# Attention with 72 passes: which engine makes the upper part of y's second half, and when

## The diff under test

The upper part of the second half of the next unit's y (512 columns, PSUM to fp16) leaves ScalarE's tile 1 and is made by VectorE in its tile 2, directly ahead of the lower part. The first half was made by VectorE before as well; its helper gets the half as an argument.

```diff
@@ ScalarE, unit @@
                     if t == 0 and not first:
                         take_sum(v - 1, 0)
-                    if t == 1 and not last:
-                        take_y(v + 1, 1)
                     if t == 4 and not first:
@@ VectorE @@
-            def take_y_high(v):
+            def take_y_high(v, cc):
-                dve.wait_ge(s("y"), 2 * v + 1)
+                dve.wait_ge(s("y"), 2 * v + cc + 1)
                 if not isinstance(v, int) or v >= 2:
                     dve.wait_ge(s("scores"), 8 * (v - 1) + 1)
                 nc.vector.nop(nofuse=True)
-                nc.vector.tensor_copy(at(y_hi, v % 2, slice(0, HALF)), ps[:, 7, :]).then_inc(s("y_hi"), 1)
+                nc.vector.tensor_copy(at(y_hi, v % 2, slice(cc * HALF, cc * HALF + HALF)), ps[:, 7, :]).then_inc(s("y_hi"), 1)
@@ VectorE, unit @@
                     if t == 2 and not last:
+                        take_y_high(v + 1, 1)
                         take_y_low(v + 1, 1)
                     if t == 2 and not first:
                         invert(v - 1, 1)
...
                     if t == 7 and not last and not nearly:
-                        take_y_high(v + 2)
+                        take_y_high(v + 2, 0)
                         take_y_low(v + 2, 0)
```

More of the change, by code:

```diff
@@ L1473, in _ @@
             x_parts(1)
-            take_y_high(0)
+            take_y_high(0, 0)
             take_y_low(0, 0)
@@ L1478, in _ @@
             x_parts(3)
-            take_y_high(1)
+            take_y_high(1, 0)
             take_y_low(1, 0)
```

## The computation

```python
def gat_layer(x, graph, W, b):          # x: (8, 1024, 64), graph: (1024, 1024)
    h = x @ W
    s = jnp.einsum('bnd,bmd->bnm', h, h) * graph
    s = jnp.where(s == 0.0, NEG_INF, s)
    a = jax.nn.softmax(s, axis=2)
    return jnp.einsum('bnm,bmd->bnd', a, h) + b
```

## Where the time went without the edit

| | before |
|---|---|
| time, median of 3 (lowest to highest) | 2087.68 us (2087.19 to 2088.44) |
| time of the profiled execution, and its span | 2086.42 us, 2084.2 us |
| busy share PE, VectorE (DVE), ScalarE (ACT), GpSimd (POOL) | 88%, 75%, 71%, 68% |
| busy in the 300 us from 1000 us on: PE, DVE, ACT, POOL | 285.72, 230.63, 245.38, 221.56 us |
| the same stretch, granted clock of TensorE | 0.99 |
| y_lo<-ps,y_hi (L1420), VectorE, 144 times | 99.2 us busy, mean 689 ns |

### Its profile

The page is one execution under the profiler, slowest core; times in us unless marked ns, Lnnn a source line. Parts: engine busy times, 40 slices in busy tenths (PEclk is TensorE's granted clock), DMA queues, the critical chain, the costliest instruction groups (busy, mean ns, idle before and its releaser), DMA issues.

```text
span 2084.2 us, 40382 instructions
## 1 busy us (share of the span) xinstructions
PE 1843.5 (88%) x10446; PEld 982.9 (47%) x10446; DVE 1569.8 (75%) x2831; ACT 1490.0 (71%) x2262; POOL 1419.4 (68%) x964
## 2 busy tenths in 40 slices
PE   7887666289999999999999999999999999999994
PEld 4443222145554554555555455545545545554552
DVE  4558997777776786777687678777768777786876
ACT  3214444278887887888788788878878887887883
POOL 0117998238876876878677687867867777786782
PEclk9989998689999999999999999999999999999997
DMA  8000000044544544554454455545446454454653
GB/s 222 21 0 1 0 0 1 11 81 86 108 88 82 108 94 81 95 106 87 79 112 84 81 105 96 97 84 101 90 78 114 84 106 86 88 109 78 98 98 65
DMA packets 635432, 167.00 MB, mean 80 GB/s; under 512 B 631920, under 2 KB 633200, under 8 KB 635376
## 3 DMA queue, kind: packets, MB, share of 16 engines
q1 hardware_dynamic: 629824, 165.10, 41.8%
q10 hardware_dynamic: 5552, 1.20, 0.4%
HBM read 13.13 MB, written 2.10 MB: 7 GB/s over the span
## 4 chain that ended last, share of the span: by engine, by line
PE 73%; issue 9%; DVE 5%; ACT 5%; POOL 4%; SPq 1%; DMA 1%; ACTq 0%; DVEq 0%; POOLq 0%
PE ps L828 20%; PE ps L841 13%; PE ps L858 12%; PE ps L863 11%; PE ps L880 4%; ACT probs L454 3%; PE ps L899 3%; PE ps L640 2%; POOL adjT L1585 2%; POOL tmp_d L1581 2%; PE ps L870 2%; PE ps L888 1%; PE ps L889 1%; PE ps L704 1%; PE ps L623 1%
## 5 line engine op out<-in xcount | busy, mean ns | idle before, releaser
L1374 DVE CUSTOM_DVE_ANT_0 masked<-ps,adj_mask,cur_scale 128x1024 f32<-128x1024 f32 x576 | 738.9, 1283 | 233.1 <-PE ps L828 144.6
L1630 POOL TENSOR_TENSOR d_lo<-probs,d_hi 128x1024 f16<-128x1024 f32 x288 | 616.8, 2142 | 77.0 <-ACT d_hi L463 76.3
L1622 POOL TENSOR_SCALAR zm<-zc 128x512 f32<-128x512 f32 x142 | 272.7, 1921 | 312.3 <-ACT zc L491 266.9
L841 PE MATMUL ps<-ident,probs 128*128 128x128 f32 x2304 | 309.2, 278 | 70.2 <-ACT probs L454 55.1
L828 PE MATMUL ps<-ax,y_hi 128*128 (+1 forms) x1152 | 348.4, 384 | 3.0 <-DVE neg_max L1374 1.9
L828 PE MATMUL ps<-ax,y_lo 128*128 (+1 forms) x1152 | 344.2, 381 | 0.0
L454 ACT ACTIVATE probs<-masked,neg_max 128x1024 f32<-128x1024 f32 x288 | 327.9, 1139 | 19.3 <-DVE inverse L1391 19.1
L841 PEld LDWEIGHTS ps<-ident,probs 128*128 128x128 f32 x2304 | 268.9, 143 | 149.9 <-issue 88.6
L454 ACT ACTIVATE probs<-masked,shift 128x1024 f32<-128x1024 f32 x288 | 329.0, 1142 | 2.6 <-DVE shift L1378 0.2
L463 ACT ACTIVATE d_hi<-probs 128x1024 f16<-128x1024 f32 x288 | 304.2, 1056 | 20.5 <-ACT probs L454 0.4
L863 PE MATMUL ps<-pt,xs 128*64 128x256 f32 x2304 | 279.4, 385 | 0.5 <-DVE osum L1399 0.5
(11 more groups left out here) (258 smaller groups left out, 2398.7 us busy)
## 6 DMA issues: line engine op xcount, KB each, us to landing
pt_hi<-d_hi SPq DMA_TRANSPOSE x288, 3.3
pt_lo<-d_lo SPq DMA_TRANSPOSE x288, 3.3
adjT<-in_adjT SPq DMA_DIRECT2D x8, 512.0 KB, 7.7
tmp_d<-in_adj SPq DMA_DIRECT2D x8, 512.0 KB, 3.9
x_nat<-in_x SPq DMA_DIRECT2D x8, 256.0 KB, 7.9
out<-x SPq DMA_DIRECT2D x4, 512.0 KB, 4.5
mask_t<-in_HT SPq DMA_DIRECT2D x2, 256.0 KB, 4.5
w_all<-in_WhT ACTq DMA_DIRECT2D x2, 256.0 KB, 6.1
```

The lines of the kernel that those rows point to most:

```text
L841: last = nc.tensor.transpose(ps[:, 4 + m // 4, m % 4 * P:m % 4 * P + P], probs[:, t % 4, m * P:m * P + P], ident[:])
L1374: nc.vector.tensor_tensor_reduce(out=masked[:, t % 2, :], in0=ps[:, 2 * (t % 2):2 * (t % 2) + 2, :].rearrange("p a b -> p (a b)"), in1=adj ...
L1622: g.tensor_scalar(zm[:], zc[:, cc, :], 0.0, -0.99, ALU.min, ALU.mult).then_inc(s("zm"), 1)
L1630: g.tensor_tensor(d_lo[:, t, :], probs[:, t, :], d_hi[:, t, :], ALU.subtract).then_inc(s("d_lo"), 1)
```

## On the chip

Run time stayed within half a per cent, down by 0.44%.

The changed kernel takes 2078.26 us (median of 5, 2076.28 to 2079.62); the kernel before takes 2087.48 us beside it (median of 5). The ratio is 0.9956, with a 95% interval of 0.9943 to 0.9970: 9.2 us, or 0.44%, faster.

What follows compares the result with a forecast made beforehand. TensorE was taken to set the pace, waiting in plain units for tile 4's exponential. 62 plain units by 0.22 us (13.6 us) plus perhaps 2 us from output units and nothing from h_batch units gave 2072 us, range 2062 to 2081 us.

Steps and rivals of the forecast that it cites:

- TensorE's wait for the exponential is where the time lies: Plain units, before tile 4: TensorE waits for that tile's exponential on ScalarE, 51.3 us in 62 waits.
- The reciprocal takes over as what holds the exponential: Tile 4's exponential: held by VectorE's reciprocal, now also behind y_hi; it starts 0.26 us after the reciprocal's start.
- the 0.72 us from y_hi to y_lo: VectorE's tile 2: y_hi with its hand-over to y_lo delays the reciprocal by about 0.72 us.
- the 0.22 us saved in each unit: Plain unit: tile 4's exponential moves from 1206.14 to about 1205.92, 0.22 us earlier rather than 0.5.
- The sum: Whole kernel: 13.6 us from plain units and perhaps 2 us from output units, some 16 us, giving 2072 us.
- The first term: Plain units: 62 of them by 0.22 us each, 13.6 us saved.
- the second term: Output units: a little more slack than plain units, giving perhaps 2 us.
- The seven units with h_batch give nothing: Units with h_batch: no gain; tile 4's exponential already waited 2.35 us for the reciprocal, TensorE busy with other work.
- VectorE's longer work costs nothing through its later masks: VectorE's longer tile 2 is paid from its idle time before tile 6's mask, so TensorE keeps the gain.
- The full relief as 0.5 us a unit: ScalarE without y_hi's copy: tile 4's exponential up to 0.5 us earlier; if the reciprocal did not hold it, about 2055 us.

## Looking back

### Why the prediction was right in its mechanism and too large in its sum

**The main cause of the outcome.** The kernel became 9.2 us faster (2087.48 to 2078.26 us) because TensorE waits once in each plain unit for the exponential of tile 4 on ScalarE, and ScalarE comes to it sooner without the copy of y_hi. It gained no more because that exponential also waits for VectorE's reciprocal, which the change put behind that same copy. With the reciprocal moved ahead of y_hi and y_lo and nothing else changed, the kernel took 2060.97 us, 17.3 us less (14.4 us of it by the lengths of the units whose clock did not differ); with the copy left out on both engines it took 2062.36 us. The kernel before took 2087.51 us beside these two.

**TensorE's wait for the exponential is where the time lies: right.** The prediction named TensorE's wait for the exponential of tile 4, 51.3 us in all, as the place of the gain. After, that wait is 40.7 us, and in the 47 plain units with a loop's register the unit got shorter by what the exponential came sooner: 0.11 and 0.12 us. The Trainium skill (Perfetto Trace Analysis, Optimization Strategy) advises finding the gaps on the engine that one optimizes for, then the semaphore update that ends them, and making that dependency start sooner. The trace agrees: TensorE was 88% busy, and 0.12 us sooner at this one gap was worth 0.11 us of the unit.

**The reciprocal takes over as what holds the exponential: right, and shown.** The trace has the exponential 0.26 us after the reciprocal's start in these 47 units, as forecast, and ScalarE idle ahead of it. Moving the reciprocal first took the changed kernel from 2078.26 to 2060.97 us and did nothing in the one before (2087.36 against 2087.51 us).

**The step that failed: the 0.72 us from y_hi to y_lo, and with it the 0.22 us saved in each unit.** The prediction had the reciprocal come 0.72 us later, which left 0.22 us of gain in a plain unit. That 0.72 us was read from one unit of the kernel before, in which both operations have fixed addresses. In 47 of the 71 units that make a second half the address comes from a loop's register, and there y_lo starts 0.81 us after y_hi (0.80 to 0.82) instead of 0.72 (0.72 to 0.73). The reciprocal's start moved by 0.82 us and not by 0.72, and what was left of the gain was 0.11 us in those 47 units instead of 0.22. Their trace rows tell the two forms apart, here one unit of each in the timeline of the changed kernel:

```profile
663.28 0.69 DVE L1412 CAST y_hi<-ps 128x512 f16<-128x512 f32 x1
664.00 0.69 DVE L1418 TENSOR_TENSOR y_lo<-ps,y_hi 128x512 f16<-128x512 f32 x1
...
684.42 0.68 DVE L1412 CAST y_hi<-ps 128x512 f32 x1
685.23 0.69 DVE L1418 TENSOR_TENSOR y_lo<-ps,y_hi 128x512 f32 x1
```

The first pair has its types printed in full, the second doesn't: its output is addressed by a register. The view of that line shows, over the whole changed kernel, a register operation on VectorE's queue for each of the 94 y_lo of that form (both halves), with its lengths in ns:

```profile
L1418 DVE TENSOR_TENSOR y_lo<-ps,y_hi x144: 690/691/692, 417.6 to 2003.7; 128x512 f32 x94, 128x512 f16<-128x512 f32 x50
L1418 DVEq ALU_OP  x94: 40/40/40, 462.5 to 1816.7; - x94
```

That the register operations take the 0.09 us is argued from the exact match of the counts and not isolated; this one lasts 0.04 us by itself, and the 94 copies of y_hi of that form have one of 0.12 to 0.15 us each.

**The sum.** Measured unit by unit between the two traces, the 47 units gained 0.11 us each, 5.3 us; the nine other plain units of the attention, with fixed addresses, 0.20 us each as a rule (0.12 us in two), 1.6 us; the output units 0.20 us each, one 0.48 us, and the one with more TensorE work 0.30 us longer, 1.2 us. That is 8.1 us of the 9.2 us between the medians; the rest is not placed. The prediction had 13.6 us for 62 plain units and 2 us for the output units. The first term was mis-sized by the 0.1 us above, some 5 us in the 47 units. It was also miscounted: the attention has 56 plain units that wait so, and the 62 waits of the view had six output units in them, which the second term counts again; six units by 0.22 us are 1.3 us. The second term was somewhat too large by itself: in the output units the exponential came 0.35 us sooner but the unit got only 0.20 us shorter, and why is open. With the first term put right the sum is some 9 us. The measured 2078.26 us lay in the stated 2062 to 2081 us near its upper end: the width of the range took up a miss of 6 us that no step had foreseen.

**The seven units with h_batch give nothing: right.** There the exponential of tile 4 starts 10.96 us into the unit instead of 10.23 us, later by the copy's 0.73 us, and the length of the unit is the same (29.98 us in both traces at the full granted clock), since TensorE has other work behind it.

**VectorE's longer work costs nothing through its later masks: right.** The prediction had the copy paid out of VectorE's idle time. The mask of tile 5 starts 0.63 us later than before the change (7.18 against 6.55 us into the unit). With the copy made on VectorE as well as on ScalarE the kernel took 2089.84 us, within the interval of no change (1.0008, 0.9998 to 1.0018).

**The full relief as 0.5 us a unit: too large.** The prediction put the time without the reciprocal's hold at about 2055 us. With the reciprocal first it was 2060.97 us, and a plain unit got 0.37 us shorter (21.34 to 20.97). The exponential of tile 2 started 2.91 us into the unit with ScalarE's copy ahead of it and 2.53 us without, only 0.38 us sooner: VectorE's shift for it (the small operation that makes the exponential's bias) was over at 2.36 us, while ScalarE, by its 0.96 us from a split to the next exponential, would have come to it at 2.29 us. In two plain units of the kernel with the reciprocal first the trace names the shift as what ended 0.15 us of ScalarE's idle time ahead of this exponential. No run took the shift away.

### What to carry to other kernels

When an operation is taken off the engine that the bottleneck waits for, look at what else the awaited operation needs, and whether the receiving engine's order puts the moved operation ahead of that. Here the move won 9.2 us with a 0.17 us reciprocal behind it and 26.5 us (2087.51 to 2060.97 us) with the reciprocal in front, some 3 us of this by units that happened to keep TensorE's higher clock, and an experiment on either half alone (the copy added on VectorE: nothing; the order alone: nothing) would not have told that. Read a duration that the sum multiplies from the form of the instruction that most of its uses have: one row of the rarer form put some 5 us too much into a sum of 16 us. And see that no unit is counted in two terms.

### What the runs showed of the hardware that was not expected

**A wait for the own engine's last result has a price.** On VectorE in the changed kernel the reciprocal, which needs nothing of y_lo, starts 0.61 us after y_lo's start, 0.08 us ahead of y_lo's end, though y_lo signals a semaphore too; y_lo, which waits for y_hi's semaphore, starts 0.72 us after it with fixed addresses and 0.81 us with one from a register, although y_hi itself takes 0.68 to 0.69 us. The Trainium skill (VectorE: DVE Perf Modes, The DRAIN you can't avoid) says that a semaphore after each of eight copies costs nothing extra. The trace agrees for the signal alone, by the 0.61 us. With a wait behind the signal the next operation starts 0.72 us after, 0.11 us more; the two pairs are not the same operations, so this is a comparison of rows and no run isolates the wait.

**The same unit takes 29.98 or 31.65 us.** In units with h_batch TensorE stands idle for 2.1 us ahead of tile 4's turn, and in some of them its granted clock is lower afterwards. Two such units of the kernel before, by windows (busy us of each engine, then the granted clock):

```profile
625.68:655.71 30.03, 27.89 (x158) 13.35 (x158) 18.56 (x35) 19.82 (x31) 16.84 (x13) 1.00 0.37 71
805.10:836.74 31.64, 29.55 (x158) 14.63 (x158) 18.66 (x35) 19.83 (x30) 16.88 (x13) 0.95 0.35 66
```

The instructions are the same. The mean of 0.95 in the second comes from a stretch at the lower of the two levels, 1.2 GHz (granted clock 0.50 from 824 to 826 us), where eight transposes took 1.95 us that took 1.09 us in the first:

```profile
643.21 1.09 PE L841 MATMUL ps<-ident,probs 128*128 128x128 f32 x8 [2.14 <-ACT probs L454]
822.57 1.95 PE L841 MATMUL ps<-ident,probs 128*128 128x128 f32 x8 [2.09 <-DVE ax L1427]
```

The Trainium skill (TensorE: Matmul & The Clock Gate, What's actually happening) puts that down to a gate that halves the clock by how busy TensorE has recently been. The trace agrees as to the level and to the idle time ahead of it, but both units had that idle time, and only one lost the clock; why that one is open. Four of the first six such units had such a stretch in the trace of the kernel before and four in that of the changed one, so this comparison isn't shifted by it. With the reciprocal first it was two, and with the copy left out on both engines three, which makes those two traces some 3 and 2 us shorter; with the copy added on VectorE alone, and with the reciprocal first in the kernel before, it was five.
